# Two gated layers with mixtures of experts: rows that carry the attention result, and expert steps that add to x with accumulating indirect DMAs

## The edit

A sorted row becomes 258 float32 words instead of 258 float16: the float16 halves of the normalised row, the attention result in float32, the token number and the gate. The buffer `rows` holds these for all tiles, in place of `xn16` and `slots`, and the scatters read it directly, without the staging copies; each waits for the attention result of its tile. The expert step finishes the rows: ScalarE applies tanh (layer 0) or silu with the row's gate (layer 1) to the down product, VectorE multiplies by the attention result that came with the row, and an indirect DMA with an addition puts the product onto `out` in DRAM, into which x was copied at the start. A slot of the ring of loaded rows, now six instead of four, is free once this DMA has landed. Layer 1 loads x from `out`. The bias b2 enters the down product as a matmul with two rows. ScalarE makes the high halves of the hidden values, both in layer 0 and one of two in layer 1. Loops over expert steps take twelve steps per turn instead of eight. The last stage is gone.

```diff
-    ROW = 2 * D + 2
+    RW = 2 * D + 2
+    ROW = 2 * RW
+    RING = 6
+    TURN = 2 * RING
-    rows_d = [nc.dram_tensor(f"sorted_rows_{l}", (SLOTS, ROW), F16, kind="Internal").ap() for l in range(2)]
-    y_d = [nc.dram_tensor(f"experts_y_{l}", (NT * P, D), F32, kind="Internal").ap() for l in range(2)]
+    rows_d = [nc.dram_tensor(f"sorted_rows_{l}", (SLOTS, RW), F32, kind="Internal").ap() for l in range(2)]
+    sums_d = out_d.rearrange("b t d -> (b t) d")
...
+        HIGH_ON_ACT = ((0, 1), (0,))
...
                 def step(s, j, r):
-                    past(sp_, L[l]["xg_t"], s - 3)
-                    past(sp_, L[l]["ids"], s - 3)
+                    past(sp_, L[l][f"st{r}"], 32 * j)
...
+                for t in range(NT):
+                    if l == 0:
+                        pool.wait_ge(L[0]["att"], t + 1)
+                    else:
+                        pool.wait_ge(LIN["att"], t // K + 1)
+                    past(pool, L[l][f"scat{t % 8}"], 16 * (t // 8))
+                    g.indirect_dma_start(rows_d[l][:, :], bass.IndirectOffsetOnAxis(pos[:, t:t + 1], 0),
+                                         rows[:, t, :], None).then_inc(L[l][f"scat{t % 8}"], 16)
...
                 for s in range(MT):
                     pool.wait_ge(S["y_v"], s + 1)
                     for t in range(2):
-                        g.indirect_dma_start(y_d[l][:, :], bass.IndirectOffsetOnAxis(ids[:, s % 4, t:t + 1], 0),
-                                             y_sb[:, s % 2, t, :], None, bounds_check=NT * P - 1,
-                                             oob_is_err=False).then_inc(S[f"st{s % 4}"], 16)
+                        to = xg[:, s % RING, t, 2 * D:2 * D + 1].bitcast(U32)
+                        g.indirect_dma_start(sums_d, bass.IndirectOffsetOnAxis(to, 0), y_sb[:, s % 4, t, :], None,
+                                             bounds_check=NT * P - 1, oob_is_err=False, compute_op=ALU.add
+                                             ).then_inc(S[f"st{s % RING}"], 16)
...
+                def of_sum(u, r):
+                    act.wait_ge(S["down"], u + 1)
+                    past(act, S["y_v"], u - 1)
+                    y = bank[:, 6 + r % 2, 0:2 * D].rearrange("p (t d) -> p t d", t=2)
+                    if l == 0:
+                        a.activation(act_y[:, r % 2, :, :], y, ACT.Tanh).then_inc(S["act_y"], 1)
+                    else:
+                        for t in range(2):
+                            a.activation(act_y[:, r % 2, t, :], y[:, t, :], ACT.Silu,
+                                         scale=xg[:, r % RING, t, 2 * D + 1:RW]).then_inc(S["act_y"], 1)
...
-                    if l == 1 and within(j + 1, NJ):
-                        for p in range(2):
-                            weigh(S, silu[:, p, :, :], 2 * j + 2 + p, p, 0)
...
+                def of_sum(u, j, r):
+                    out, rows_att = y_sb[:, r % 4, :, :], xg[:, r % RING, :, D:2 * D]
+                    free = S[f"st{(r - 4) % RING}"]
+                    past(dve, free, 32 * (2 * j + (r - 4) // RING + 1))
+                    if l == 0:
+                        dve.wait_ge(S["act_y"], u + 1)
+                        v.tensor_tensor(out, bank[:, 6 + r % 2, 0:2 * D].rearrange("p (t d) -> p t d", t=2), rows_att,
+                                        ALU.mult).then_inc(S["y_att"], 1)
+                        dve.wait_ge(S["y_att"], u + 1)
+                        v.scalar_tensor_tensor(out=out, in0=act_y[:, r % 2, :, :], scalar=1.0, in1=out, op0=ALU.add,
+                                               op1=ALU.mult).then_inc(S["y_v"], 1)
+                    else:
+                        dve.wait_ge(S["act_y"], 2 * u + 2)
+                        v.tensor_tensor(out, act_y[:, r % 2, :, :], rows_att, ALU.mult).then_inc(S["y_v"], 1)
...
                         out = bank[:, 6 + r % 2, t * D:t * D + D]
+                        pe.matmul(out, ones16[0:2, :], b2[:, l, e, :].rearrange("h o d -> h (o d)"), start=True, stop=False)
```

More of the change, by code:

```diff
@@ L81, in build @@
         x_sb = sb("x_sb", [P, NT, D], F32)
[L82 to L85 removed]
+        rows = sb("rows", [P, NT, RW], F32)
+        xnt_last = sb("xnt_last", [P, K, D], F32)
         w1_16 = sb("w1_16", [P, E, 2, FF], F16)
@@ L163, in build @@
         h16 = sb("h16", [P, 2, 2, C, TS], F16)
[L164 to L175, removed]
+        y_sb = prob[:, :, :].rearrange("p a n -> p (a n)").rearrange("p (s t d) -> p s t d", t=2, d=D)
+        act_y = tv[:, 0:2 * TS].rearrange("p (s t d) -> p s t d", s=2, t=2)
         scratch = [work[:, :, :].rearrange("p a n -> p (a n)"),
@@ L182, in build @@
         PER = SLOTS // P
-        REPEAT = min(n for n in range(1, PER + 1) if PER % n == 0 and PER // n * ROW // 2 <= 2 * C * TS)
+        REPEAT = min(n for n in range(1, PER + 1) if PER % n == 0 and PER // n * RW <= 2 * C * TS)
         pad_rows = h16[:, :, :, :, :].rearrange("p a b c n -> p (a b c n)").bitcast(I32)[
-            :, 0:PER // REPEAT * ROW // 2].rearrange("p (r n) -> p r n", n=ROW // 2)
+            :, 0:PER // REPEAT * RW].rearrange("p (r n) -> p r n", n=RW)
+        HIGH_ON_ACT = ((0, 1), (0,))
         bank = ctx.enter_context(nc.psum_tensor("bank", [P, 8, 512], F32))
@@ L197, in build @@
         s_step = sem("s_step")
-        s_out = [sem(f"s_out{p}") for p in range(2)]
+        s_sums = sem("s_sums")
+        s_b2_16 = sem("s_b2_16")
+        s_b2_in = sem("s_b2_in")
         NORM_STEPS = 2 * KU + 2 + 3 * NEWTON
@@ L203, in build @@
                  "stats", "norm_step", "rstd", "xn", "hi", "lo", "xt", "xts", "logits", "lg", "onehot", "routed", "rank",
-                 "staged", "scat00", "scat01", "scat02", "scat03", "scat10", "scat11", "scat12", "scat13",
-                 "ld0", "ld1", "ld2", "ld3", "xg_t", "xg_s", "up", "h", "h_hi", "h_lo", "down", "y_v",
-                 "ids", "st0", "st1", "st2", "st3"]
+                 "scat0", "scat1", "scat2", "scat3", "scat4", "scat5", "scat6", "scat7",
+                 "xg_t", "xg_s", "up", "h", "h_hi", "h_hi_v", "h_lo", "down", "act_y", "y_att", "y_v"
+                 ] + [f"ld{r}" for r in range(RING)] + [f"st{r}" for r in range(RING)]
         ONLY = [["t_mm", "t_hi", "t_lo", "v_mm", "v_hi", "v_lo", "score", "rmax", "expd", "rcp", "pt", "pt_hi",
                  "pt_lo", "pv", "att"],
-                ["y_in0", "y_in1", "silu", "times_att", "added0", "added1", "under_top", "gate_e"]]
+                ["under_top", "gate_e", "gate"]]
         L = [{n: sem(f"{n}_{l}") for n in NAMES + ONLY[l]} for l in range(2)]
@@ L213, in build, with xnt, att @@
                                             "qts", "out", "att"]}
[L214 to L226, removed]
+        def xnt(b):
+            if isinstance(b, int) and b == NB - 1:
+                v = xnt_last[:, :, :]
+            else:
+                v = rows[:, K * b + K:K * b + 2 * K, D:2 * D] if isinstance(b, int) else \
+                    rows[:, bass.ds(K * b + K, K), D:2 * D]
+            return v.bitcast(F16).rearrange("p k (h n) -> p h k n", h=2)
+        def att(b):
+            return tiles(rows, b)[:, :, D:2 * D]
         def tiles(t, b):
@@ L234, in unit, with unit_hl @@
             return t[:, bass.ds(KU * u, KU)] if not isinstance(u, int) else t[:, KU * u:KU * u + KU]
[L236 to L248, removed]
+        def unit_hl(u):
+            return unit(rows, u)[:, :, 0:D].bitcast(F16).rearrange("p k (h d) -> p k h d", h=2)
         def unit_rows(t, u):
@@ L312, in _ @@
                     s_small, 16)
+            for l, b in enumerate((eb2, fb2)):
+                sp_.dma_start(b2_rows[l * E:l * E + E, :], b).then_inc(s_b2, 16)
             weights = (ew1, ew2)
             for u in range(2):
-                load_x(2 + u, 1, u)
+                load_x(0, 2 + u, 1, u)
             for e in range(2):
@@ L344, in step @@
                         L[l][f"ld{r}"], 16)
-                for p in range(2):
-                    for k in range(K):
-                        sp_.wait_ge(L[l][f"scat{p}{k}"], 16 * NB // 2)
-                for s in range(4):
+                for i in range(8):
+                    sp_.wait_ge(L[l][f"scat{i}"], 16 * NT // 8)
+                for s in range(RING):
                     step(s, 0, s)
[L350 to L369, removed]
+                with sp_.Fori(1, MT // RING) as j:
+                    for r in range(RING):
+                        step(RING * j + r, j, r)
+                for s in range(MT // RING * RING, MT):
+                    step(s, s // RING, s % RING)
+                for r in range(RING):
+                    sp_.wait_ge(L[l][f"st{r}"], 32 * len(range(r, MT, RING)))
             experts(0)
@@ L373, in _ @@
             for j in range(2):
-                load_pair(j)
+                for p in range(2):
+                    load_x(1, 2 * j + p, j, p)
             for e in range(2):
@@ L377, in _ @@
             with sp_.Fori(1, NJ - 1) as j:
-                load_pair(j + 1)
```

(137 more changed lines are left out.)

174 lines of the change are left out of this document (61 added, 113 removed).

## What the kernel has to compute

```python
xn = _layernorm(x)
s = softmax_attention(xn, Wq, Wk, Wv)                  # layer 0, 16 sequences of 512
logits = xn @ gate_w + gate_b                          # the larger index of the top two
g = silu(2 * (gelu(xn @ w1[e] + b1[e]) @ w2[e] + b2[e]))
x = x + s * g
xn = _layernorm(x)
s = linear_attention(xn, W_qkv)                        # layer 1, 16 heads of 8
p = softmax(xn @ router_W + router_b)                  # top one
g = silu(p[e] * (relu(xn @ W1[e] + b1[e]) @ W2[e] + b2[e]))
x = x + s * g
```

## Where the time went without the edit

| | before |
|---|---|
| median of three runs | 775.26 us |
| profiled execution, its own time | 772.8 us |
| span of the profiled execution | 771.0 us |
| PE (TensorE matmul) busy | 516.4 us (67%) |
| PEld (weight load) busy | 424.9 us (55%) |
| DVE (VectorE) busy | 638.9 us (83%) |
| ACT (ScalarE) busy | 450.3 us (58%) |
| POOL (GpSimd) busy | 419.2 us (54%) |
| mean DMA rate | 84 GB/s |

### Profiler output for the unedited kernel

How to read it: one execution, slowest core, us unless ns; L and a number is a source line. 1 busy time by engine, 2 the same in 40 slices (tenths; PEclk the granted TensorE clock), 3 DMA queues, 4 the chain that set the end, 5 groups by cost and what they waited for, 6 DMA issues and landing times.

```text
span 771.0 us, 19759 instructions
## 1 busy us (share of the span) xinstructions
PE 516.4 (67%) x5739; PEld 424.9 (55%) x5740; DVE 638.9 (83%) x1560; ACT 450.3 (58%) x1049; POOL 419.2 (54%) x490
## 2 busy tenths in 40 slices
PE   1234579999998889899102344667776898899500
PEld 0133357777777779788102231445555887798500
DVE  7999797887877889889399978788887898898566
ACT  3455258888885445445266665689986454444243
POOL 3666048888402565556436642888880555565523
PEclk9975699999999999999655555799999999999955
DMA  9319901111101222222343110111111222222195
GB/s 241 109 56 360 284 19 43 44 45 45 55 1 34 76 80 70 67 75 67 94 125 111 54 56 1 38 46 41 45 41 39 72 75 70 75 79 66 31 272 163
DMA packets 77750, 64.84 MB, mean 84 GB/s; under 512 B 7962, under 2 KB 69728, under 8 KB 77696
## 3 DMA queue, kind: packets, MB, share of 16 engines
q1 hardware_dynamic: 68608, 47.27, 21.7%
q0 software_dynamic: 9088, 16.88, 6.8%
HBM read 32.77 MB, written 33.18 MB: 86 GB/s over the span
## 4 chain that ended last, share of the span: by engine, by line
PE 43%; DVE 37%; issue 8%; ACT 7%; DMA 3%; POOL 1%; DVEq 1%; SPq 0%; ACTq 0%; POOLq 0%
PE bank L1170 13%; PE bank L1169 12%; PE bank L1171 11%; PE bank L1256 3%; DVE x_sb L781 3%; DVE stats L795 3%; DVE ss L1023 2%; PE bank L1356 2%; DVE w L263 2%; DVE h L1110 2%; DVE h L1112 2%; DVE nw_a L833 1%; DVE work L777 1%; ACT tv L543 1%; DVE mv L825 1%
## 5 line engine op out<-in xcount | busy, mean ns | idle before, releaser
L511 POOL DMA_INDIRECT experts_y<-prob,ids x156 | 155.2, 995 | 165.4 <-DVE prob L1117 138.8
L702 ACT ACTIVATE pt<-bank,b 128x256 f32<-128x256 f32 x312 | 122.6, 474 | 140.2 <-PE bank L1171 131.1
L500 POOL DMA_INDIRECT sorted_rows<-w_in,pos_io x128 | 125.2, 978 | 34.4 <-issue 33.9
L1169 PE MATMUL bank<-w,h 128*128 x624 | 122.8, 219 | 4.5 <-DVE h L1112 4.4
L1170 PE MATMUL bank<-w,h 128*128 x624 | 119.9, 220 | 0.2
L1171 PE MATMUL bank<-w,h 128*128 x624 | 119.8, 220 | 0.0
L1112 DVE TENSOR_TENSOR h<-pt,h 128x512 f16<-128x512 f32 x156 | 111.5, 715 | 5.4
L1169 PE MATMUL bank<-xgt,w 128*128 128x256 f16 x312 | 85.5, 274 | 1.7 <-DVE xgt L1099 1.7
L1171 PE MATMUL bank<-xgt,w 128*128 128x256 f16 x312 | 85.5, 274 | 0.0
L1170 PE MATMUL bank<-xgt,w 128*128 128x256 f16 x312 | 85.4, 274 | 0.0
L1110 DVE CAST h<-pt 128x512 f16<-128x512 f32 x156 | 74.1, 475 | 11.0 <-ACT pt L702 9.6
(11 more groups left out here) (219 smaller groups left out, 1667.4 us busy)
## 6 DMA issues: line engine op xcount, KB each, us to landing
sorted_rows<-h SPq DMA_DIRECT2D x2, 5031.0 KB, 25.4
xg<-sorted_rows SPq DMA_DIRECT2D x78, 129.0 KB, 2.2
h<-experts_y SPq DMA_DIRECT2D x10, 512.0 KB, 5.5
x_sb<-in_L_attn_x SPq DMA_DIRECT2D x8, 512.0 KB, 5.4
w_in<-in_L_ffn_w SPq DMA_DIRECT2D x16, 256.0 KB, 3.2
w_in<-in_L_ffn_W SPq DMA_DIRECT2D x16, 256.0 KB, 3.1
out<-x_sb SPq DMA_DIRECT2D x8, 512.0 KB, 4.0
experts_y<-prob,ids POOLq DMA_INDIRECT x156
```

The costliest lines, as they stand in the source:

```text
L500: g.indirect_dma_start(rows_d[l][:, :], bass.IndirectOffsetOnAxis(pos_io[:, p, k:k + 1], 0), row_io[:, p, k, :].bitcast(F16), None).then_i ...
L511: g.indirect_dma_start(y_d[l][:, :], bass.IndirectOffsetOnAxis(ids[:, s % 4, t:t + 1], 0), y_sb[:, s % 2, t, :], None, bounds_check=NT * P ...
L702: a.activation(h32[:, g, c * TS:c * TS + TS], bank[:, 2 + 2 * (r % 2) + g, c * TS:c * TS + TS], ACT.Gelu if l == 0 else ACT.Relu, bias=b1[ ...
L1169: pe.matmul(out, left(0), right(0), start=start, stop=False)
```

## Measured

Slower: a run takes 3.1% more time than it did.

The changed kernel takes 799.24 us (four runs, 798.2 to 800.84) against 774.93 us for the kernel before beside it: a ratio of 1.031, with a 95% interval of 1.028 to 1.034. It is slower by 24 us; 24 us faster was forecast. The mean granted TensorE clock was 0.87 of full speed in the profile before and 0.88 after, so the clock is not what made it slower.

The account below looks back on a forecast made before the run. TensorE was taken to bound looped expert steps (ScalarE after the change), VectorE the stages between and behind them; -65 us removed and +41 us added gave -24, so 751 us, range 724 to 787.

Parts of the forecast that it names:

- GpSimd's time for the accumulating DMA: Expert steps: the issue was named in the ring slot's round, but GpSimd's time for it had no term.
- 2 for the slot: Expert steps: a ring slot comes free only when the accumulating DMA has landed; +2 us allowed.
- 4 for loop gaps: Expert loops: twelve steps per turn instead of eight save one gap per layer, 4 us together.
- The forecast's rival: Ring slot's round: 13 us per us of longer landing, about 816 us at 5 us longer; slower overall had chance 0.12.
- The bias matmul: Expert steps, down product: the matmul that brings in b2 had no term in the sum.
- ScalarE's added work: Expert steps: ScalarE at 3.6 us in layer 0 (+20 us) and 3.3 in layer 1 (+7), over TensorE's 3.1.
- The last stage: End of the kernel: 39 us follow the last landing; a short multiply and one landing replace them, about 37 us go.
- The norm stage of layer 1: Middle of the kernel: four periods lose VectorE's gate multiplications and addition to x, 22 us, and silu, 2 more.
- The wait for the last scatters: Between attention and experts: last scatter, its landing and first load stand in the way, about +6 us per layer, +12.

## Afterwards

### Why the prediction was wrong

**The main cause.** The addition in the DMAs made the kernel slower, and mostly through GpSimd. GpSimd needs 1.64 us to issue an accumulating indirect DMA of 128 rows, against 1.00 us for the plain store in the kernel before. With two issues and two gaps of 0.3 us, GpSimd needs 3.9 us for a step that took TensorE 3.1 us. It is occupied in this way for 300.5 of the 317.9 us between its first and its last store in the two expert stages, so it sets the pace of nearly all of the 78 steps. With the addition taken out of the DMAs alone, the kernel took 771.62 us instead of 799.24 us, no more than the kernel before. With plain writes and a GpSimd copy of 0.73 us that nothing uses before each, it took 801.81 us. That fill is 9 us larger than what the addition takes of GpSimd, so an estimate of the part that GpSimd's time brings back by itself is 21 of the 28 us or more; how the rest divides between it and the longer landing stays open.

**The step that failed: GpSimd's time for the accumulating DMA was put at nothing.** The engine that bounds the steps was said to be TensorE, and ScalarE after the change. GpSimd had no term in the sum; its issue was named, without a price, as one part of the round of a ring slot, and of the accumulating DMA only the landing was looked at, as a danger, with 2 us allowed. The bound was GpSimd. The expert stages were forecast at +25 us (27 for ScalarE, 2 for the slot, less 4 for loop gaps); they measured +61 us.

**Luck in the forecast's number.** With plain writes, no bias matmul and slots freed early, all three together, the kernel took 753.77 us, close to the 751 us of the forecast. That is in part luck. The expert stages were then 17 us longer than before instead of 25, the norm stage of layer 1 gave 9 us less than forecast, and the waits for the scatters cost 6 us more, so the errors of the terms partly cancel.

**The landing and the ring slot: right in kind, too small in the sum.** The forecast's rival was that a slot, freed only when the DMA has landed, comes back too late, at 13 us of the kernel for each us by which the landing exceeds a plain one of 2.1 us. The landing did grow to 3.5 us (2.5 us with the addition taken out), and freeing the slot before the landing gave 13.3 us (785.93 us), where the rival's price gives 13 to 18 us. That is no test of the price, since GpSimd's 0.56 us more per issue lies in the same round of the slot. By the rival alone the kernel would have come to 751 + 18 = 769 us, still faster than before, so it is not what turned the result. Even with plain writes, the freed slots were worth 9.5 us once the bias matmul was out (763.25 to 753.77 us).

The Trainium skill, in "DMA: Bandwidth & Descriptors" under "Anatomy of one DMA — SWDGE (gpsimd) path", gives a fixed 2.0 us and the bytes over 436 GB/s for a DMA that GpSimd issues. By that an estimate for 64 KB is 2.15 us; the plain writes landed in 2.5 us and the accumulating ones in 3.5 us, so for the latter the measurement decides against the formula. The same page, under "SWDGE vs HWDGE vs iDMA", says that accumulation in a DMA is to be had only through GpSimd; no run here tried another engine.

**The bias matmul: left out of the sum.** A matmul with two rows of contraction was taken for nothing. Its group shows 224 ns and its weight load 90 ns, as against 219 and 98 ns for 128 rows, and the two of a step take 0.31 us of 3.40 us in the chain of the kernel with plain writes. Left out of the kernel with plain writes it gave 8.4 us (771.62 to 763.25 us), not the 24 us that 0.31 us a step would make, for the late loads came next: freeing the slots gave another 9.5 us; left out of the changed one it gave 3 us (796.24 us, and the ranges of the runs overlap), as GpSimd sets the pace there. The Trainium skill, "TensorE: Matmul & The Clock Gate", section "LDWEIGHTS (loading the stationary operand)", says that a weight load is timed by its columns and not by its rows; the 90 ns beside 98 ns agree.

**ScalarE's added work: right size, wrong place.** The forecast had 3.6 us of ScalarE per step in layer 0. The groups of the kernel after give 4 x 0.466 + 2 x 0.630 + 0.367 = 3.49 us, the last from this group of layer 0 (333 to 390 us):

```profile
L651 ACT ACTIVATE tv<-bank 128x256 f32<-128x256 f32 x14 | 5.1, 367 | 0.0
```

This is less than GpSimd's 3.9 us, and ScalarE waited 85 us for the up-matmuls, so the 27 us that were forecast for it are not where the time went. With plain writes, no bias matmul and early slots, the expert stages were still 8.2 and 9.1 us longer than before, some 12 us of it in the steps. There ScalarE's activation was the largest line of layer 1's chain (17%), but TensorE's lines together had more (36%); that ScalarE's work makes these 12 us was not shown.

**The last stage: right.** 37 us were to go. 38.9 us stood between the last landing and the end; some 3.6 us stand there in the kernel after, so about 35 us went.

**The norm stage of layer 1: right in kind, over-sized.** 24 us were forecast by taking VectorE's removed work away; 15.4 us came (91.5 to 76.1 us). The chain of the kernel before had the multiplication by the attention result in each period, and that of the kernel after has ScalarE's normalisation (start us, us, what; before, then after):

```profile
393.57 2.28 DVE work L777 x2
...
411.57 2.28 DVE work L777 x2
```

```profile
425.94 6.27 ACT tv L480 x16
441.51 5.87 ACT tv L480 x15
...
456.77 5.87 ACT tv L480 x15
```

A period fell from 18.0 us (411.57 less 393.57) to 15.3 us (456.77 less 441.51), not by the 5.5 us of VectorE's removed work: ScalarE's activations, which had run beside it (16 of them from 393.6 us on, for 6.3 us), were next in line.

**The wait for the last scatters: right in layer 0, too small in layer 1.** 6 us per layer were forecast. Layer 0 cost 7.5 us. In layer 1 the attention result comes in batches of four tiles. When the last batch but one is done (608.7 us), GpSimd still has eight scatters to issue, back to back at 0.97 + 0.30 us, and the last DMA is issued at 618.6 us, 7 us after the last attention result began at 611.6 us. With landing and load the stage took 10.8 us more, though the attention before it ended 4 us sooner within its stage.

### What to carry to other kernels

Before an addition is moved into a DMA, price the issue of that DMA on the engine that issues it, from a row of the same kind and not from a plain store, and multiply by the issues per step: an engine that waited 139 us in the profile before can be the bound after. When several engines are within 15% of each other in a step (here GpSimd 3.9, ScalarE 3.5, TensorE 3.4 us and the round of the ring slot), taking away one limit pays only up to the next, so the gain from one undone edit can be less than what that edit costs: the bias matmul gave 3 us beside the accumulating DMAs and 8 us beside plain ones. A dummy instruction that fills an engine up is only as good as its size: compare the engine's occupied time, gaps included, in both runs. A ring whose slots come free at the landing of a store carries issue, landing and load in its round; copying out the few words that the store needs frees it earlier.

### What the runs showed of the hardware that was not expected

- An accumulating indirect DMA of 128 rows of 512 bytes to DRAM took GpSimd 1.64 us, a plain one 1.08 us in the otherwise same kernel, made 112 packets more, and landed 1.0 us later (3.5 against 2.5 us). Its cost did not depend on whether the offsets lay in a small tile of their own (1652 ns) or among the loaded rows (1642 ns).
- A matmul with two rows of contraction cost TensorE as much as one with 128: 224 ns against 219 ns in its group, 0.15 us each in the chain.
- With 156 copies of 128x512 words on GpSimd beside its work, VectorE's multiplication of 128x512 elements took 777 ns on average, against 693 ns in the kernel without the copies.
